# The edge softmax of a graph network: segment maxima by two scans and two corrections, with carries and exponentials turned on TensorE

### What is the reference?

```python
a = jnp.sum(a * alpha_dot, axis=-1, keepdims=True)         # (E, 4, 1): one score for each edge and head
amax = jax.ops.segment_max(a, dst, num_segments=n)         # largest score among a node's edges
ex = jnp.exp(a - amax[dst])
den = jax.ops.segment_sum(ex, dst, num_segments=n)
alpha = ex / (den[dst] + 1e-16)
...
agg = jax.ops.segment_sum(alpha * h, dst, num_segments=n)  # messages h weighted, summed by node
```

### What was edited?

- The chunks are padded to 3200 edges (25 tiles), the padding belonging to nodes of its own.
- The penalties are made on VectorE at the start of the attention pass, from a destination line that is loaded there. Two more arrays of penalties are made there, by whether an edge has another node than the first or the last edge of its chunk. A transfer also fills the padding of the scores.
- In the softmax pass the scores are loaded in two halves, and each of the two scans runs as two halves. There is no second scan of each direction: two element-wise operations take the maximum with the carried value plus the penalty.
- The chunks' end values are turned into one row by TensorE, scanned in a row of 128 on one partition, and turned back.
- The exponentials are not stored: 25 transposes and 7 copies bring them to the layout in which they are read. The pass spread_exps is gone.
- The two memsets of the sums on GpSimd are in the softmax pass, after the last subtraction.

```diff
-CHUNK = EPAD // CHUNKS
+CHUNK = -(-NG * TG // CHUNKS) * P
...
+        at = 4 * COLS - (3 * CHUNK + 1)
+        pen = sums_T[:, at:at + CHUNK + 1]
+        pen_first, pen_last = (sums_T[:, at + n * CHUNK + 1:at + (n + 1) * CHUNK + 1] for n in (1, 2))
...
+                        line = A["dst_line"]
+                        for h in range(HEADS):
+                            src = bass.AP(line.tensor, line.offset, [[CHUNK, CHUNKS], [1, CHUNK + 2]])
+                            sp.dma_start(line_i[h * CHUNKS:(h + 1) * CHUNKS, :], src).then_inc(line_loaded, 16)
+                        sp.dma_start(scores_T[:, EPAD:], x[0:HEADS, 0:CHUNKS * CHUNK - EPAD]).then_inc(rest_stored, 16)
...
+                        dve.wait_ge(line_loaded, 16 * HEADS)
+                        nc.vector.tensor_copy(line_f, line_i).then_inc(pens, 1)
+                        dve.wait_ge(pens, 1)
+                        nc.vector.tensor_tensor(pen, line_f[:, 1:CHUNK + 2], line_f[:, 0:CHUNK + 1], ALU.not_equal).then_inc(pens, 1)
+                        nc.vector.tensor_scalar(pen_first, line_f[:, 1:CHUNK + 1], line_f[:, 1:2], LOWEST, ALU.not_equal, ALU.mult).then_inc(pens, 1)
+                        nc.vector.tensor_scalar(pen_last, line_f[:, 1:CHUNK + 1], line_f[:, CHUNK:CHUNK + 1], LOWEST, ALU.not_equal, ALU.mult).then_inc(pens, 1)
+                        dve.wait_ge(pens, 2)
+                        nc.vector.tensor_scalar(pen, pen, LOWEST, None, ALU.mult).then_inc(pens, 1)
...
+            HALF = CHUNK // 2
+            TILES, PER = CHUNK // P, 4
+            FIRST = -(-HALF // P)
+            BANKS = -(-TILES // PER)
+            ROW = HEADS * CHUNKS
...
+                SCANS, CARRIES, SHARES = 11, 13, 18
                 with nc.Block() as block:
                     @block.sync
                     def _(sp):
+                        for n in range(2):
+                            sp.dma_start(score[:, n * HALF:(n + 1) * HALF], flat_in[:, n * HALF:(n + 1) * HALF]).then_inc(loaded[n], 16)
                         with nc.allow_non_contiguous_dma(reason="the nodes at the chunks' ends, once"):
-                            for h in range(HEADS):
-                                src = bass.AP(line.tensor, line.offset, [[CHUNK, CHUNKS], [1, CHUNK + 2]])
-                                sp.dma_start(dst_i[h * CHUNKS:(h + 1) * CHUNKS, :], src).then_inc(loaded, 16)
-                                for n in range(2):
+                            for n in range(2):
+                                for h in range(HEADS):
                                     ends = bass.AP(line.tensor, line.offset + (CHUNK if n else 1), [[1, 1], [CHUNK, CHUNKS]])
-                                    sp.dma_start(ends_i[h:h + 1, n, :], ends).then_inc(loaded, 16)
-                            sp.dma_start(score, flat_in).then_inc(loaded, 16)
-                            for n, last in enumerate((fwd[:, CHUNK - 1:CHUNK], bwd[:, 0:1])):
-                                sp.wait_ge(done, ENDS[n])
-                                sp.dma_start(chunk_ends[n, :].unsqueeze(1), last).then_inc(moved, 16)
-                                sp.wait_ge(moved, 64 * n + 16)
-                                sp.dma_start(state[:, n, :], chunk_ends[n, :].rearrange("(h k) -> h k", h=HEADS)).then_inc(moved, 16)
-                                sp.wait_ge(done, CARRIES[n])
-                                sp.dma_start(chunk_carries[n, :].rearrange("(h k) -> h k", h=HEADS), carry[:, n, n:n + CHUNKS]).then_inc(moved, 16)
-                                sp.wait_ge(moved, 64 * n + 48)
-                                sp.dma_start(start[:, n:n + 1], chunk_carries[n, :].unsqueeze(1)).then_inc(moved, 16)
-                        sp.wait_ge(exped, 1)
-                        sp.dma_start(flat_out, score).then_inc(stored, 16)
-                        sp.wait_ge(stored, 16)
+                                    sp.dma_start(ends_i[:, n, h * CHUNKS:(h + 1) * CHUNKS], ends).then_inc(ends_loaded, 16)
                     @block.vector
                     def _(dve):
@@ -2236,83 +2248,67 @@
                         def scan(out, p, v, initial):
                             return nc.vector.tensor_tensor_scan(out, p, v, initial, ALU.add, ALU.max)
-                        dve.wait_ge(loaded, 16 * (3 * HEADS + 1))
-                        then(nc.vector.tensor_copy(dst_f, dst_i))
+                        then(nc.vector.memset(lowest[:, :], LOWEST))
+                        then(nc.vector.memset(carry[:, :, :], LOWEST))
+                        then(nc.vector.memset(pen_c[:, :, :], 1.0))
+                        dve.wait_ge(loaded[0], 16)
+                        then(scan(fwd[:, 0:HALF], pen[:, 0:HALF], score[:, 0:HALF], LOWEST))
+                        dve.wait_ge(loaded[1], 16)
+                        then(scan(fwd[:, HALF:CHUNK], pen[:, HALF:CHUNK], score[:, HALF:CHUNK], fwd[:, HALF - 1:HALF]))
+                        back_pen, back_fwd, back_top = pen[:, 1:CHUNK + 1][:, ::-1], fwd[:, ::-1], top[:, ::-1]
+                        then(scan(back_top[:, 0:HALF], back_pen[:, 0:HALF], back_fwd[:, 0:HALF], LOWEST))
+                        dve.wait_ge(ends_loaded, 16 * 2 * HEADS)
                         then(nc.vector.tensor_copy(ends_f[:, :, :], ends_i[:, :, :]))
-                        then(nc.vector.tensor_tensor(pen, dst_f[:, 1:CHUNK + 2], dst_f[:, 0:CHUNK + 1], ALU.not_equal))
-                        then(nc.vector.tensor_scalar(pen, pen, LOWEST, None, ALU.mult))
-                        then(nc.vector.memset(carry[:, :, :], LOWEST))
-                        then(nc.vector.memset(pen_c[:, :, :], 0.0))
-                        then(nc.vector.tensor_tensor(pen_c[:, 0, 1:CHUNKS], ends_f[:, 1, 0:CHUNKS - 1], ends_f[:, 1, 1:CHUNKS], ALU.not_equal))
-                        then(nc.vector.tensor_tensor(pen_c[:, 1, 0:CHUNKS - 1], ends_f[:, 0, 0:CHUNKS - 1], ends_f[:, 0, 1:CHUNKS], ALU.not_equal))
+                        by_head = pen_c[:, :, :].rearrange("p n (h k) -> p n h k", h=HEADS)
+                        nodes = ends_f[:, :, :].rearrange("p n (h k) -> p n h k", h=HEADS)
+                        then(nc.vector.tensor_tensor(by_head[:, 0, :, 1:CHUNKS], nodes[:, 1, :, 0:CHUNKS - 1], nodes[:, 1, :, 1:CHUNKS], ALU.not_equal))
+                        then(nc.vector.tensor_tensor(by_head[:, 1, :, 0:CHUNKS - 1], nodes[:, 0, :, 0:CHUNKS - 1], nodes[:, 0, :, 1:CHUNKS], ALU.not_equal))
                         then(nc.vector.tensor_scalar(pen_c[:, :, :], pen_c[:, :, :], LOWEST, None, ALU.mult))
-                        then(scan(fwd, pen[:, 0:CHUNK], score, LOWEST))
-                        dve.wait_ge(moved, 32)
-                        then(scan(carry[:, 0, 1:CHUNKS + 1], pen_c[:, 0, :], state[:, 0, :], LOWEST))
-                        dve.wait_ge(moved, 64)
-                        then(scan(fwd, pen[:, 0:CHUNK], score, start[:, 0:1]))
-                        back_pen, back_fwd, back_out = pen[:, 1:CHUNK + 1][:, ::-1], fwd[:, ::-1], bwd[:, ::-1]
-                        then(scan(back_out, back_pen, back_fwd, LOWEST))
-                        dve.wait_ge(moved, 96)
-                        then(scan(carry[:, 1, 0:CHUNKS][:, ::-1], pen_c[:, 1, :][:, ::-1], state[:, 1, :][:, ::-1], LOWEST))
-                        dve.wait_ge(moved, 128)
-                        then(scan(back_out, back_pen, back_fwd, start[:, 1:2]))
-                        then(nc.vector.tensor_tensor(score, score, bwd, ALU.subtract))
+                        then(scan(back_top[:, HALF:CHUNK], back_pen[:, HALF:CHUNK], back_fwd[:, HALF:CHUNK], top[:, HALF:HALF + 1]))
+                        dve.wait_ge(turned, 2)
+                        then(scan(carry[:, 0, 1:ROW + 1], pen_c[:, 0, :], ends_ps[0:1, P:2 * P], LOWEST))
+                        then(scan(carry[:, 1, 0:ROW][:, ::-1], pen_c[:, 1, :][:, ::-1], ends_ps[0:1, 0:P][:, ::-1], LOWEST))
+                        dve.wait_ge(turned, 4)
+                        for n, at in enumerate((0, CHUNK)):
+                            then(nc.vector.scalar_tensor_tensor(start[:, n:n + 1], ends_ps[:, 2 * P + n:2 * P + n + 1], pen[:, at:at + 1], lowest[:, :],
+                                                                ALU.add, ALU.max))
+                        then(nc.vector.scalar_tensor_tensor(top, pen_first, start[:, 0:1], top, ALU.add, ALU.max))
+                        then(nc.vector.scalar_tensor_tensor(top, pen_last, start[:, 1:2], top, ALU.add, ALU.max))
+                        nc.vector.tensor_tensor(share[:, 0:FIRST * P], score[:, 0:FIRST * P], top[:, 0:FIRST * P], ALU.subtract).then_inc(done, 1)
+                        nc.vector.tensor_tensor(share[:, FIRST * P:CHUNK], score[:, FIRST * P:CHUNK], top[:, FIRST * P:CHUNK], ALU.subtract).then_inc(done, 1)
+                    @block.tensor
+                    def _(pe):
+                        pe.wait_ge(done, SCANS)
+                        nc.tensor.transpose(ends_ps[0:1, 0:P], top[:, 0:1], ident[:, :]).then_inc(turned, 1)
```

(110 more changed lines are left out.)

### Where does the old version spend its time?

One profiled execution on the slowest core, in us unless ns is written; L12 is line 12 of the kernel. 1 busy time (PEld: TensorE's weight loads), 2 busy tenths in 40 slices (PEclk: granted clock), 3 DMA queues, 4 the chain that ended last, 5 costly groups with the idle time before them and its releaser, 6 DMA issues. The chain is left out here.

```text
span 6382.5 us, 222418 instructions
## 1 busy us (share of the span) xinstructions
PE 5592.3 (88%) x76769; PEld 4395.9 (69%) x76769; DVE 4128.0 (65%) x11379; ACT 2435.8 (38%) x6601; POOL 4074.9 (64%) x4031
## 2 busy tenths in 40 slices
PE   5898898788788859999999999999838879999998
PEld 3666666566666648888888888888727634777776
DVE  5566666345555547888888888888658775444443
ACT  3222222112222226777777777777600012111111
POOL 2777777577777746777777777777400012777776
PEclk9999999898888868999999999999869956999999
DMA  2444444455554533333333333333327502555554
GB/s 78 125 139 136 135 138 135 107 138 134 132 131 132 135 90 81 94 97 95 95 97 95 95 97 94 95 97 94 88 78 198 147 8 62 144 140 140 140 140 117
DMA packets 735477, 720.04 MB, mean 113 GB/s; under 512 B 249274, under 2 KB 594602, under 8 KB 734674
## 3 DMA queue, kind: packets, MB, share of 16 engines
q1 hardware_dynamic: 547154, 396.46, 21.8%
q0 software_dynamic: 188160, 321.38, 20.2%
HBM read 557.61 MB, written 159.75 MB: 112 GB/s over the span
## 5 line engine op out<-in xcount | busy, mean ns | idle before, releaser
L892 POOL DMA_INDIRECT l_edge_g<-node_table,l_edge_idx x2352 | 2249.0, 956 | 1003.3 <-issue 671.1
L938 PE MATMUL l_edge_win_ps<-l_edge_hot,l_edge_prod 128*32 128x40 f32 (+1 forms) x47040 | 1217.2, 227 | 300.8 <-issue 193.5
L938 PEld LDWEIGHTS l_edge_win_ps<-l_edge_hot,l_edge_prod 128*32 128x32 f32 x47040 | 1147.2, 116 | 462.6 <-issue 413.9
L966 ACT ACTIVATE l_edge_h<-l_edge_h_ps 128x256 f32<-128x256 f32 (+1 forms) x784 | 342.7, 437 | 2321.9 <-PE l_edge_h_ps L913 2098.2
L1002 DVE TENSOR_TENSOR l_edge_prod<-l_edge_w_ps,l_edge_g 128x512 f32<-128x512 f32 x588 | 406.1, 691 | 1216.4 <-DMA l_edge_g<-node_table,l_edge_idx 950.5
L1887 POOL DMA_INDIRECT att_g<-node_table,att_ends x784 | 896.6, 1144 | 286.1 <-issue 245.6
L1889 POOL DMA_INDIRECT att_g_dst<-node_table,att_ends x784 | 795.5, 1015 | 239.7 <-issue 239.7
L1909 PE MATMUL att_turn<-ident,sums_T 128*128 128x128 f32 (+1 forms) x4704 | 696.2, 284 | 38.0 <-ACT sums_T L1997 30.1
L1997 ACT ACTIVATE sums_T<-att_turn 128x512 f32<-128x512 f32 (+1 forms) x1176 | 662.8, 595 | 119.3 <-PE att_turn L1909 112.8
L920 PEld LDWEIGHTS l_edge_w_ps<-l_edge_wo,l_edge_h 64*128 64x128 f32 (+1 forms) x4704 | 501.3, 189 | 286.6 <-issue 244.1
L920 PE MATMUL l_edge_w_ps<-l_edge_wo,l_edge_h 64*128 64x192 f32 (+1 forms) x4704 | 676.8, 349 | 0.0
(11 more groups left out here) (281 smaller groups left out, 9319.8 us busy)
## 6 DMA issues: line engine op xcount, KB each, us to landing
l_edge_hot<-hot_tiles SPq DMA_DIRECT2D x392, 320.0 KB
hot_tiles<-l_edge_hot SPq DMA_DIRECT2D x196, 320.0 KB
l_messages<-att_rows SPq DMA_DIRECT2D x196, 320.0 KB, 2.8
sum_msg<-l_messages SPq DMA_DIRECT2D x196, 320.0 KB, 3.5
l_edge_g<-node_table,l_edge_idx POOLq DMA_INDIRECT x2352
att_g<-node_table,att_ends POOLq DMA_INDIRECT x784
att_ea<-in_edge_attr_T SPq DMA_DIRECT2D x196, 64.0 KB
att_g_dst<-node_table,att_ends POOLq DMA_INDIRECT x784
```

Source lines behind the costliest of these rows:

```text
L892: pool.indirect_dma_start(g[s][:, t, :], None, rows_of, bass.IndirectOffsetOnAxis(idx[s][:, t:t + 1], 0)).then_inc(fetched[s], 16)
L938: return nc.tensor.matmul(win[n * VC:(n + 1) * VC, block * W:(block + kinds) * W], q[:, t, lo:lo + VC], to[:, t, kind:kind + kinds, :], st ...
```

### How long did it take before?

| | |
|---|---|
| median of 3 runs | 6368.14 us (6365.52 to 6386.07) |
| profiled execution, its time and span | 6384.29 us, 6382.5 us |
| busy PE, DVE, ACT, POOL | 5592.3 us (88%), 4128.0 us (65%), 2435.8 us (38%), 4074.9 us (64%) |
| mean granted clock of TensorE | 0.924 |
| from the softmax pass's first transfer to the first matmul that sums messages | 4611.84 to 4740.60 us |

### Did it help?

Change in run time: -1.3%.

The changed kernel takes 6289.95 us, the median of four runs (6283.85 to 6295.11), against 6367.54 for the kernel before: a ratio of 0.9871, 95% interval 0.9851 to 0.9892, 77.6 us less.

The account below looks back on a forecast made before the run. The prediction took a non-overlapping serial chain of 128.8 us between attention and message summing as the bound; cut to 52, 77 us go and 5 return: 6368 - 77 + 5 = 6296 us, 8 times in 10 between 6278 and 6320.

Parts of the forecast that it names:

- the stretch stands in the end one for one: Between attention and the summing of messages: a 128.8 us serial chain, so what leaves it should leave the kernel's end too.
- the new chain takes 52 us: New softmax pass from its first transfer to the next pass's first products: links sum to 52 us, against 128.8.
- The two terms too large: Softmax pass's first half of the scores, about 6.5 us; next pass's messages and first products, about 6 us.
- the time given back at the start of attention is 5 us: Attention's start: about 11 us of penalties mostly hide in VectorE's 20.68 us wait; 1.6 MB queued ahead of weights, charged 5.
- the memsets close the pass: End of softmax pass: exponentials, transposes and copies run beside GpSimd's memsets, which last 10.85 us and close the pass.
- The way to the other side: Dense passes after the stretch: shorter TensorE rest costs 5% of 1640 us, 82 us lost, time 6378; slower given 0.02.
- everything else stays as it is: Outside the stretch and attention's start: the loops themselves are unchanged, so no term was counted for them.

### Why was the prediction right?

The forecast was 6296 us, a gain of 72; the kernel took 6289.95, a gain of 77.6 (ratio 0.9871, interval 0.9851 to 0.9892), and 6280.75 and 6287.55 when it was measured again, gains of 88.6 and 81.1. The main cause is that the stretch between the attention pass and the first sum of messages, a serial chain in which TensorE has almost nothing to do, fell from 128.8 us to 48.6, while the start of attention, which took over the penalties, rose from 37.4 to 39.7.

**That the stretch stands in the end one for one: right, and shown to some 5 us.** With eleven idle scans put into the changed kernel, so that the stretch was 127.2 us again, the time was 6365.18 us, 0.9992 of the kernel before (0.9983 to 1.0002).

**That the new chain takes 52 us: right, 3.4 us too long.** Half the scores landed 4.6 us after the first transfer (6.5 forecast). The scans took 14.2 (13.6); end nodes, turns and carry scans 3.9 (4.5); two corrections and the subtraction 10.7 (10.6). The memsets and the end of the pass took 11 (10.85), and the next pass needed 4.1 us until its first matmul (6). That is 48.6. The two terms too large, by 1.9 us each, were the ones that rest on transfers. The first was scaled from the four times larger load of the kernel before; for the second there was no row, as the memsets covered that wait in the kernel before.

**That the time given back at the start of attention is 5 us: oversized.** It was 2.3. VectorE's work of 10.9 us went wholly into its wait for the weights, as forecast, with 2.77 us of wait left. The 1.6 MB ahead of the weights cost less than charged: the weights were there 23.4 us after the pass's first transfer in place of 21.3. What the start waits for is the first gather, whose edge ends are issued behind the weights, 1.7 us later than before (21.7 us after the first transfer in place of 20.0); so most of the 2.3 us is the time of issuing the lines. This error and the 3.4 us of the chain point the same way: together they are the 6 us by which the gain was forecast too small.

**That the memsets close the pass: right.** They ended 4.8 us behind the last copy of the exponentials. With the memsets put back into the next pass the stretch was 4.0 us longer; cut in pieces and run as soon as each part of the buffer was free, they vanished from the chain and the stretch was 45.3 us.

**The way to the other side, that a shorter rest costs TensorE its clock: wrong in this kernel.** The passes behind the stretch took 1633.4 us at a granted clock of 0.91 behind a pause of 49 us, and 1633.8 at 0.91 behind one of 127.

**That everything else stays as it is: not quite, and the closeness of 77.6 to the 77.9 of the traces is in part luck.** The pass that sums messages, its loop unchanged, took 328.4 us from first to last matmul in the trace of the kernel before and 318.8 in the changed kernel's, with 39.1 and 28.6 us of TensorE waiting for VectorE's additions. In three measurements the gain was 77.6, 88.6 and 81.1 us, where stretch and start account for 77.9, 77.4 and 76.9. So a few microseconds most likely come from outside the stretch; why that pass has two lengths is open.

Where the 80 us of the stretch came from, by undoing parts of the changed kernel: with the exponentials again stored, loaded and turned in a pass of their own the stretch was 24.2 us longer (6315.13 us in all). With four scans and two trips of the carries through device memory it was 30.6 longer (6326.39 us). With the penalties made in the softmax pass it was 16.1 longer, of which 2.0 came back in attention; there the median, 6294.05 us, rose by less than that, within the scatter. The memsets made 4.0. Together that is 74.9 of 80.2 us. The scans and the carries don't add up: 7.3 us for four scans alone, 14.1 for the carries alone, 30.6 for both, because with four scans the backward direction can't start before the forward carry has come back, and the trip of 14 us is made twice. These differences of single traces hold about 1 us of scatter each, from when the scores land.

### What carries over to other kernels?

Where passes are cut off from each other and one of them is a chain of single operations, read it from the timeline, link by link: here a microsecond of it was a microsecond of the kernel, to some 5 us in 80, and the sum of the links was the forecast. What is constant and can be made ahead belongs in an earlier pass, under a wait of the engine that makes it; the price is the time of issuing its loads ahead of what that pass waits for. A correction applied after the fact may be worth more than its own time, when it lets two slow trips across the partitions be made as one. And compare the untouched passes too before a gain is put down to the edit alone.

### What did the runs show of the hardware?

- A store of one fp32 value from each of 128 partitions to device memory held up the load that waited for it for 7.8 us (two such stores at once; 6.9 to 8.0 for one, in two other kernels). VectorE had the values in a row 10.7 us after its scan; with the columns turned on TensorE it had them after 0.75 us.
- A scan on VectorE took 6.83 to 6.88 us for 3200 columns, 2.15 ns each at most; a correction with two inputs from on-chip memory took 3.55, 1.11 ns each. The two scans on 128 columns of one partition took 0.41 us each.
- Loads of 1.6 MB in all landed 9.9 us after issue when they stood first in their engine's queue, and 20.5 us after issue when another engine issued them while SyncE issued 2.4 MB of other input. SyncE's issues became slower as well (5.81 us for four, against 2.39).
- A copy of 64 columns on VectorE took 5.39 us beside a memset on GpSimd (in two kernels) and 0.20 without it, while a subtraction of 1536 columns with two inputs and two carry scans were not slowed beside such memsets (1.75 and 0.85 us in both).
- One and the same loop of matmuls and VectorE additions took 317 to 319 us in twelve traces and 328 to 329 in two, without a longer operation: TensorE's 96 waits for an addition were 0.4 us each in place of 0.3. No run tells why.
